# Causal masks of the first attention of a decoder layer: a quarter of each mask moved into spare columns of the heads, the rest put on as 64-row products in four quarters of TensorE

## The chip, the cores and the metric

The kernel runs on one core of one Trainium2 chip. The time is the device time of one execution in microseconds (us); the median of several executions is compared. Engines are called as in the profile: PE (TensorE, matrix products), PEld (its weight loads), DVE (VectorE), ACT (ScalarE), POOL (GpSimd), SP (SyncE, which issues DMAs).

## The reference

The kernel computes one decoder layer for 4 sequences of 256 tokens of width 256. It has a differential attention with a causal mask ("the first attention"), an attention against a context, and a feed-forward block that has an attention of its own (16 heads, width 128) and a mixture of 8 experts, two for each token. Only the first attention matters here:

```python
causal = jnp.where(jnp.tril(jnp.ones((S, S), dtype=bool)), 0.0, -1e+30)
s1 = jnp.einsum('bhqd,bhkd->bhqk', q1, k1) * scale + causal      # 32 heads of width 8
s2 = jnp.einsum('bhqd,bhkd->bhqk', q2, k2) * scale + causal      # 32 heads, 8 groups of keys
a1, a2 = softmax(s1), softmax(s2)
attn = einsum(a1 - lam_full * a2, v) * (1 - LAMBDA_INIT)
```

A query must not see a later key: its score gets -1e30. Of a block of 128 queries by 128 keys on the diagonal, half is masked: a whole quarter (the first 64 queries against the last 64 keys) and two triangles, each in a block of 64 by 64 on the diagonal.

## The kernel before, in words

Five engine programs run beside each other and are tied by semaphores. All walk through one list, `ORDER`, written out by hand: its steps are (kind, sequence, step, number), kind "F" for the front of a sequence b (first attention and the attention against the context), "B" for its feed-forward attention and its routing, "M" for expert tiles. Each engine does its part of each step in the order of that list.

Heads of width 8 are packed into 64 rows. `qpack` and `kpack` hold for each token and head (a slot of `SLOT` = 64 columns) six groups of 8 columns with the high, middle and low bf16 parts of the rotated head, so that one bf16 product gives the scores nearly in full precision. Columns 48 to 50 of the queries take the negated maxima later (by DMA, from `mrow`), with 1.0 in those columns of the keys; columns 51 to 63 are zero in both. `pads` writes the zeros of `qpack` for sequences 2 and 3 (L1313), L1717 those of sequence 0 and L2042 those of sequence 1. The packed rows are filled by ACT and DVE (`pack`, `pack_queries`, `pack_keys`), turned by PE (L804) and evacuated to `QT` and `KT`, where one head takes 64 partitions and a pair of heads 128.

The scores are computed twice. First for the maxima: step "max" (24 for each sequence, `MAX_STEPS`) fills two PSUM banks with 1024 columns of scores, query by key, and DVE reduces them (`maxima1`, L1347). For the first tile of queries a step has 4 pairs of heads and 128 keys, for the second tile 2 pairs and 256 keys. Then, transposed, for the exponentials: for each of 8 groups g, "sTa" fills two double banks (keys 0 to 127, all queries), "sTb" one (keys 128 to 255, the second tile of queries), ACT takes the exponential of each (L1837), and "pv" multiplies them with the values (L904, L907). Products of one step alternate between the two halves of 64 rows (`half`, a = 0 or 1) and between its two banks, so that the halves work at the same time.

The mask comes last in each step, as two products more, one for each bank (L848, L878, L891): the stationary operand is the 128 by 128 identity, the moving operand `maskb` or `maskTb` (zero, and -1e30 beyond the diagonal), repeated over the 4 or 2 blocks of the diagonal in that bank. The result is added to the scores in PSUM. That makes 512 columns for each of the two products at 32 of the 96 "max" steps and at the 32 "sTb" steps, and 256 columns at the other 64 "max" steps and at the 64 halves of "sTa". The semaphore that tells DVE or ACT of the filled banks is raised by the second mask product.

PSUM has 8 banks; "max", "sTa" and "sTb" take pairs of banks in turn (three pairs in the first half of the order, two later), and PE waits until the earlier user of a pair has emptied it. In the first part of the order the maxima of sequence 1 lie between the attention steps of sequence 0, later the maxima of 2 and 3 lie beside the projections ("p3") of the feed-forward attention of an earlier sequence, and `attention13` mixes the first attention of sequences 2 and 3 with the feed-forward attention of sequences 0 and 1.

Of the kernel before, what the change touches and what calls it, by code (L numbers as in the profile page):

```python
# [9 lines left out]
P = 128  # L10
B, T, D = 4, 256, 256
TT, DT = T // P, D // P
H1, G1, HD1 = 32, 8, 8
REP1 = H1 // G1
PTN = 6
SLOT = 64
# [3 lines left out]
E, F = 8, 512  # L20
# [13 lines left out]
NEG = -1e30  # L34
# [6 lines left out]
BF16 = mybir.dt.bfloat16  # L41
# [363 lines left out]
def decoder_kernel(nc, x, xT, ctxT, w1qkv, w1o, lam, w2q, w2k, b2, nw, w3q, w3k, w3v, w3o, gate,  # L405
                   e1, e3, e2, rope1, rope3, out):
    ctx = ExitStack()
    with ctx:
        def sb(name, shape, dt=F32):
            return ctx.enter_context(nc.sbuf_tensor(name, shape, dt))  # L410
# [28 lines left out]
        identb = sb("identb", [P, P], BF16)  # L439
        maskb = sb("maskb", [P, P], BF16)  # L440
        maskTb = sb("maskTb", [P, P], BF16)
# [51 lines left out]
        def back_of(buffers, x):  # L493
# [5 lines left out]
        fronts = {"X": front_of(fx, fx_early[6], rt2X, *fx_early[3:6], fx_early[1], 1),  # L499
                  "Y": front_of(fy[1:], *fy_early[2:7], fy_early[8], TT)}  # L500
# [7 lines left out]
        def fr(b):  # L508
            return fronts[FRONT_SET[b]]
# [13 lines left out]
        zrow = sb("zrow", [P, DX])  # L523
        trib = sb("trib", [P, P], BF16)
        warmb = sb("warmb", [P, 512], BF16)
        onesb = sb("onesb", [P, P], BF16)
        e1024 = sb("e1024", [P, E])
        full8 = sb("full8", [P, E])
# [58 lines left out]
        pads_made = sem("pads_made")  # L587
        first_pads = sem("first_pads")
        late_pads = sem("late_pads")
# [5 lines left out]
        pool_step = sem("pool_step")  # L595
# [159 lines left out]
        def _(pe):  # L755
            mm = pe.matmul

            def fill(ins, name):
                ins.then_inc(banks.filled[banks.of(name)], 1)
# [60 lines left out]
            def turn_q(b, t):  # L820
# [3 lines left out]
                for s in range(2):  # L824
                    if s:
                        banks.wait_empty(pe, (b, "qt", t, s))
                    turn16((b, "qt", t, s), lambda j: fr(b).qpack[:, t, 32 * s + 2 * j:32 * s + 2 * j + 2, :].rearrange("p a c -> p (a c)"))

            def max_scores(b, n):

                F, name = fr(b), (b, "max", n)
                banks.wait_empty(pe, name)
                warm(name)
                if n == 0:
                    for t in range(TT):
                        banks.wait_emptied(pe, (b, "kt", t))
                        for i in range(2):
                            banks.wait_emptied(pe, (b, "qt", t, i))
                s, t, j0, pairs = MAX_STEPS[n]
                keys = P * (t + 1)  # L840
                o = two(banks.of(name)).rearrange("p (a j k) -> p a j k", a=2, k=keys)
                for j in range(j0, j0 + pairs):
                    for a in range(2):
                        half = slice(64 * a, 64 * a + 64)
                        mm(o[:, a, j - j0, :], F.QT[half, q_at(s, j), t * P:(t + 1) * P], F.KT[half, s * G1 + (j * 2) // REP1, 0:keys],  # L845
                           start=(j == j0), stop=True, skip_group_check=True)
                for a in range(2):
                    last = mm(o[:, a, :, keys - P:keys], identb[:], maskb[:].unsqueeze(1).broadcast_to([P, pairs, P]),  # L848
                              start=False, stop=True, skip_group_check=True)
                fill(last, name)  # L850

            def turn_maxima(b, half):
                F, name = fr(b), (b, "mx", half)
# [3 lines left out]
                for t in range(TT):  # L857
                    last = pe.transpose(two_bf16(banks.of(name))[0:96, t * P:(t + 1) * P], F.mpart[:, half, t].rearrange("p i h -> p (i h)"), identb[:])
                fill(last, name)

            mask2 = maskTb[:].unsqueeze(1).broadcast_to([P, 2, P])

            def scoresT(b, g):
                F = fr(b)
                banks.wait_empty(pe, (b, "exp", g, 0))
                warm((b, "exp", g, 0))
                if g % (G1 // 2) == 0:
                    pe.wait_ge(ld_mx, 96 * (2 * b + g // (G1 // 2) + 1))
                for s in range(2):
                    name = (b, "exp", g, s)  # L870
                    if s:
                        banks.wait_empty(pe, name)
                    o = two(banks.of(name)).rearrange("p (a j q) -> p a j q", a=2, q=T)
                    for a in range(2):
                        half = slice(64 * a, 64 * a + 64)
                        mm(o[:, a], F.KT[half, s * G1 + g, 0:P], F.QT[half, q_at(s, 2 * g):q_at(s, 2 * g) + 2, :], start=True, stop=True)
                    for a in range(2):
                        last = mm(o[:, a, :, 0:P], identb[:], mask2, start=False, stop=True, skip_group_check=True)  # L878
                    fill(last, name)

            def scoresT_second(b, g):
                F, name = fr(b), (b, "exp", g, 2)
                banks.wait_empty(pe, name)
                o = two(banks.of(name)).rearrange("p (a s j q) -> p a s j q", a=2, s=2, j=2)
                for s in range(2):
                    for a in range(2):
                        half = slice(64 * a, 64 * a + 64)
                        mm(o[:, a, s], F.KT[half, s * G1 + g, P:T], F.QT[half, q_at(s, 2 * g):q_at(s, 2 * g) + 2, P:T], start=(s == 0), stop=True,
                           skip_group_check=True)
                for a in range(2):  # L890
                    last = mm(o[:, a].rearrange("p s j q -> p (s j) q"), identb[:], maskTb[:].unsqueeze(1).broadcast_to([P, 4, P]),  # L891
                              start=False, stop=True, skip_group_check=True)
                fill(last, name)

            def values1(b, g):
                F, name = fr(b), (b, "pv", g)
# [346 lines left out]
            for t in range(NT):  # L1243
                pe.wait_ge(ld_yg[t], 16)
                for j in range(TOPK):
                    last = mm(one(t)[:, 0:D], dg[:, t, j, :], yg[:, t, j, :], start=False, stop=(j == TOPK - 1))
# [3 lines left out]
        def _(dve):  # L1250
            v = nc.vector
# [29 lines left out]
            def pack_keys(b, t):  # L1281
                F = fr(b)
                if t:
                    banks.wait_filled(dve, (b, "kt", 0))
                elif b:
                    banks.wait_filled(dve, (b - 1, "kt", 1))
                dve.wait_ge(low1, b * TT + t + 1)
                for a in range(2):
                    for slots, src in (((0, 3, 5), F.hib), ((1, 4), F.midb), ((2,), F.lob)):
                        for sl in slots:  # L1290
                            last = v.tensor_copy(F.kpack[:, :, a, sl * 8:sl * 8 + 8], src[:, t, 512:640].rearrange("p (h d) -> p h d", d=HD1))
                last.then_inc(packed_k2 if t else packed_k, 1)

            def pack_queries(b, t):
# [11 lines left out]
                dve.wait_ge(low1, b * TT + t + 1)  # L1306
                pack_q(5, 1, F.lob).then_inc(packed_q, 1)

            def pads(b):

                F = fr(b)
                banks.wait_filled(dve, (b - 1, "pv", G1 - 1))
                v.memset(F.qpack[:, :, :, 48:SLOT], 0.0).then_inc(late_pads, 1)  # L1313
                v.tensor_copy(F.Vx[:, :, :, 0:HD1], early_values[:].rearrange("p t (g d) -> p t g d", d=HD1))

            def sum_first(t):
# [397 lines left out]

            v.memset(warmb[:], 0.0).then_inc(warmb_made, 1)

            v.memset(fr(0).qpack[:, :, :, 48:SLOT], 0.0).then_inc(first_pads, 1)  # L1717
            for x in "YX":
                F = fronts[x]
                v.memset(F.kpack[:], 0.0)  # L1720
# [23 lines left out]
            for i in range(NE, NTILE):  # L1744
# [5 lines left out]
                if E + 1 < i - NE < E + 2 + NT:  # L1750
                    t = i - NE - (E + 2)
# [24 lines left out]
        def _(act):  # L1776
            a_ = nc.scalar
# [24 lines left out]
            def pack(b, t):  # L1802

                F = fr(b)
                if b > 1:
                    act.wait_ge(late_pads, b - 1)
                elif b == 0:
                    act.wait_ge(first_pads, 1)
                elif t == 0:
                    act.wait_ge(pads_made, 1)  # L1810

                def pack_q(lo, k, src):
                    return a_.copy(F.qpack[:, t, :, lo * 8:(lo + k) * 8].rearrange("p h (c d) -> p h c d", c=k),
                                   src[:, t, 0:512].rearrange("p (h d) -> p h d", d=HD1).unsqueeze(2).broadcast_to([P, 64, k, HD1]))

                act.wait_ge(mid1, b * TT + t + 1)
                pack_q(0, 3, F.hib)
                pack_q(3, 2, F.midb)
                act.wait_ge(low1, b * TT + t + 1)
                keys = packed_keys(b, t)  # L1820
                if b < 2:
                    for a in range(2):
                        for slots, src in (((0, 3, 5), F.hib), ((1, 4), F.midb), ((2,), F.lob)):
                            for sl in slots:
                                last = a_.copy(keys[:, :, a, sl * 8:sl * 8 + 8], src[:, t, 512:640].rearrange("p (h d) -> p h d", d=HD1))
                    last.then_inc(packed_k if b else packed_k2, 1)
                pack_q(5, 1, F.lob).then_inc(packed_q if b == 1 else packed_q2, 1)
# [180 lines left out]
        def _(pool):  # L2008
# [30 lines left out]
            p_.memset(full8[:, 0:1], -1.0)  # L2039
            pool.wait_ge(pool_step, 2)  # L2040
            p_.tensor_copy(identb[:], ident[:]).then_inc(consts_made, 1)
            p_.memset(fronts["X"].qpack[:, :, :, 48:SLOT], 0.0).then_inc(pads_made, 1)  # L2042

            def split1(b, t):

# [146 lines left out]
```

## Time and profile before

| | |
|---|---|
| median of 3 runs | 832.57 us (826.34 to 833.49) |
| the profiled execution's own time | 830.91 us |
| its span in the profile | 829.2 us |
| mean granted TensorE clock | 0.961 of full speed |
| PE busy | 721.2 us, 87% of the span |
| DVE, ACT, POOL busy | 479.8, 353.6, 276.8 us |

The profile shows one execution. Busy time is the time in which an engine had at least one instruction under way; for PE it includes the time in which a product drains. The chain of waits follows the work that ended last back through what released it, so that its pieces add up to the span. The clock is that granted to PE, as a share of 2.4 GHz.

### The profile page before, as it was taken

What the parts mean: (1) busy time and instruction counts of PE and PEld (TensorE: products, weight loads), DVE (VectorE), ACT (ScalarE), POOL (GpSimd) and SP (SyncE); (2) the same over time, 40 slices, a digit from 0 to 9 for tenths busy, and PEclk for the clock granted to TensorE, in tenths of its full rate; (3) what the DMA queues carried; (4) which work ended last, traced back from release to release, by engine and by line L of the source; (5) the groups of instructions that cost most, each with busy time, mean ns of one, the idle gap of its engine ahead of it and who ended that gap; (6) DMA issues with size and microseconds to landing.
All of it is one profiled execution on the core that took longest, in us unless ns stands there. A gap on an engine that the chain in (4) does not pass through costs nothing.

```text
span 829.2 us, 12712 instructions
## 1 busy us (share of the span) xinstructions
PE 721.2 (87%) x4618; PEld 483.2 (58%) x4621; DVE 479.8 (58%) x1124; ACT 353.6 (43%) x719; POOL 276.8 (33%) x284
## 2 busy tenths in 40 slices
PE   9869788888878997989699989789889899899995
PEld 4524233336544555866345558578778675788883
DVE  7778666457656546556575342665563426974422
ACT  4465333566235564423345622346653104643331
POOL 2220000223442243234622312547553325543221
PEclk9979999999999999999799999999999799999999
DMA  9930003030000000000000000600004711111104
GB/s 245 234 78 1 10 4 152 3 115 14 2 9 2 3 2 1 1 14 1 29 1 4 1 1 1 228 27 1 1 1 153 249 30 59 58 52 52 39 33 159
DMA packets 31261, 42.86 MB, mean 52 GB/s; under 512 B 3744, under 2 KB 22944, under 8 KB 30944
## 3 DMA queue, kind: packets, MB, share of 16 engines
q1 hardware_dynamic: 28080, 33.51, 13.7%
q0 software_dynamic: 2976, 8.17, 3.1%
q8 instruction: 39, 0.64, 0.3%
q10 hardware_dynamic: 144, 0.36, 0.1%
q14 instruction: 22, 0.18, 0.1%
HBM read 27.00 MB, written 14.63 MB: 50 GB/s over the span
## 4 chain that ended last, share of the span: by engine, by line
PE 60%; DVE 24%; ACT 7%; issue 5%; DMA 2%; SPq 1%; POOL 1%; DVEq 0%; ACTq 0%
DVE negmX L1347 6%; PE psK L1175 4%; PE psK L1064 3%; PE psA L904 3%; PE psK L1002 2%; PE psS L780 2%; PE psS L1207 2%; PE psS L1064 2%; PE psS L1209 2%; PE psS L1208 2%; PE psS L848 2%; PE psK L1046 2%; PE psS L1002 2%; PE psS L804 2%; PE psA L1064 2%
## 5 line engine op out<-in xcount | busy, mean ns | idle before, releaser
L1347 DVE TENSOR_REDUCE negmX<-psS 128x4 f32<-128x1024 f32 (+1 forms) x62 | 74.5, 1219 | 23.6 <-PE psS L848 23.1
L1837 ACT ACTIVATE PTX<-psS 128x1024 f32<-128x1024 f32 x66 | 66.3, 1034 | 30.7 <-PE psS L878 27.4
L1919 ACT ACTIVATE P3Y<-psK,mx3Y 128x128 f32<-128x128 f32 x96 | 39.1, 420 | 67.7 <-DVE mx3Y L1533 67.7
L2071 POOL TENSOR_TENSOR rbY<-rbY,rope3s 128x512 f32<-128x512 f32 x30 | 38.7, 1289 | 86.8 <-ACT rbY L1907 86.6
L2079 POOL TENSOR_TENSOR rc3Y<-sm3Y,neg 128x4 f32<-128x4 f32 x24 | 24.3, 1014 | 121.2 <-ACT P3Y L1919 115.4
L2048 POOL TENSOR_TENSOR rt1X<-rt1X,acc 128x640 f32<-128x640 f32 x6 | 9.2, 1541 | 141.7 <-DVE acc L1274 141.7
L845 PE MATMUL psS<-KTX,QTX 64*128 64x128 bf16 (+1 forms) x332 | 25.2, 253 | 20.0 <-DVE negmX L1347 14.2
L2075 POOL TENSOR_TENSOR QK3Y<-raY,rbY 128x512 f32<-128x512 f32 x30 | 39.2, 1305 | 9.6 <-DVE raY L1516 6.1
L2101 POOL DMA_INDIRECT xg<-xs_dram,gidx x23 | 27.5, 1197 | 39.0 <-DVE xel L1695 33.1
L848 PE MATMUL psS<-maskb,identb 128*128 128x256 bf16 (+1 forms) x156 | 38.9, 333 | 0.0
L1002 PE MATMUL psK<-nTY,wq 128*128 128x256 f32 x144 | 37.2, 405 | 0.7 <-DVE total L1584 0.4
L2107 POOL DMA_INDIRECT y_dram<-ysb,yslot x23 | 23.7, 1029 | 41.5 <-ACT ysb L1969 37.2
L1175 PE MATMUL psK<-ew,hT 128*128 x152 | 35.9, 380 | 0.9 <-ACT hT L1962 0.9
L1705 DVE TENSOR_TENSOR hid<-sil,psS 128x512 f32<-128x512 f32 x19 | 13.0, 686 | 37.0 <-PE psS L1209 36.1
L845 PEld LDWEIGHTS psS<-KTX,QTX 64*128 64x128 bf16 x332 | 9.8, 96 | 40.1 <-DVE negmX L1347 21.2
L1002 PEld LDWEIGHTS psK<-nTY,wq 128*128 128x128 f32 x144 | 28.7, 205 | 5.5 <-DVE total L1584 0.6
L1384 DVE COPY OTX<-psA 128x512 f32<-128x512 f32 x24 | 16.6, 690 | 24.3 <-PE psA L907 24.3
L1209 PE MATMUL psS<-ew,xeh 128*128 x76 | 30.1, 396 | 0.0
L1175 PEld LDWEIGHTS psK<-ew,hT 128*128 128x128 f32 x152 | 27.5, 190 | 4.1 <-issue 1.1
L1516 DVE TENSOR_TENSOR raY<-psK,rope3s 128x512 f32<-128x512 f32 x22 | 15.1, 688 | 25.2 <-ACT rbY L1907 25.2
L1906 ACT COPY rbY<-psK 64x512 f32<-64x512 f32 x22 | 12.8, 582 | 39.2 <-PE psK L1002 39.1
L1018 PE MATMUL psK<-QK3Y 128*128 128x256 f32 x96 | 29.1, 386 | 0.0
(521 smaller groups left out, 1910.4 us busy)
## 6 DMA issues: line engine op xcount, KB each, us to landing
ew<-in_e SPq DMA_DIRECT2D x24, 512.0 KB, 6.9
xs_dram<-zrow SPq DMA_DIRECT2D x1, 8256.0 KB, 41.2
wq<-in_w3q SPq DMA_DIRECT2D x1, 2048.0 KB, 10.2
wo<-in_w3o SPq DMA_DIRECT2D x1, 2048.0 KB, 8.2
yg<-y_dram SPq DMA_DIRECT2D x8, 256.0 KB, 4.6
out<-acc SPq DMA_DIRECT2D x8, 128.0 KB, 1.7
xTsX<-in_xT SPq DMA_DIRECT2D x3, 256.0 KB, 4.2
xsX<-in_x SPq DMA_DIRECT2D x3, 256.0 KB, 2.6
```

The lines of the kernel that those rows point to most:

```text
L845: mm(o[:, a, j - j0, :], F.QT[half, q_at(s, j), t * P:(t + 1) * P], F.KT[half, s * G1 + (j * 2) // REP1, 0:keys], start=(j == j0), stop=Tr ...
L848: last = mm(o[:, a, :, keys - P:keys], identb[:], maskb[:].unsqueeze(1).broadcast_to([P, pairs, P]), start=False, stop=True, skip_group_ch ...
L1002: last = mm(one(banks.of(name))[:, a * T:(a + 1) * T], w[:, k, n * P:(n + 1) * P], bk(b).nT[:, k, :], start=(k == 0), stop=(k == DT - 1))
L1018: mm(o[a][:, P:384], q[:, P:T], k[:, :], start=False, stop=True, skip_group_check=True)
L1064: last = mm(one(banks.of(name))[:, 0:D], bk(b).QK3[:, G3 + h, t * P:(t + 1) * P], wo3[:, h, :], start=(h == 0), stop=(h == H3 - 1))
L1175: last = mm(o[:, 0:D], hT[:, i % 2, f * P:(f + 1) * P], w[:, 2048 + f * D:2048 + (f + 1) * D], start=(f == 0), stop=(f == FT - 1))
L1209: last = mm(o, xeh[:, i % 2, rows], wl[:, lo + k * F:lo + (k + 1) * F], start=False, stop=(k == DT - 1))
L1347: empty(v.tensor_reduce(fr(b).negm[:, half, t, :, s, j:j + pairs], two(banks.of(name)).rearrange("p (a j k) -> p a j k", a=2, j=pairs), AX ...
L1837: empty(a_.activation(F.PT[:, (3 * g + c) % PTN, :], two(banks.of(name)), ACT.Exp, scale=HD1 ** -0.5), name)
L1919: ins = a_.activation(S.P3[:, i, a, lo:hi], scores[:, lo:hi], ACT.Exp, bias=S.mx3[:, i, 2 * t + k:2 * t + k + 1], accum_out=S.sm3[:, i, 2 ...
L2071: p_.tensor_tensor(S.rb[:, i], S.rb[:, i], rope3s[:, 1, :].unsqueeze(1).broadcast_to([P, 2, T]), ALU.mult)\
L2075: p_.tensor_tensor(S.QK3[:, 2 * n:2 * n + 2, :], S.ra[:, i], S.rb[:, i], ALU.add).then_inc(summed3[b], 1)
```

## The change

Columns 51 and 52 of each slot, zero before, now carry the masked quarter. In the keys, column 51 + t holds 1.0 for the last 64 tokens of tile t (constant `upper`, copied into `kpack` each time that keys are packed); in the queries, column 51 + t holds -1e30 for the first 64 tokens of tile t. Their product adds -1e30 in the score products themselves. The products with the identity then only put on the two triangles of each diagonal block: for each of the two banks two products of 64 rows by 64 columns, of a quarter of TensorE each, in place of one of 128 by 128.

```diff
+        upper = sb("upper", [P, TT, TT], BF16)
...
+            def triangles(blocks, mask, n):
+                for a, o in enumerate(blocks):
+                    for h in range(2):
+                        own, at = slice(64 * h, 64 * h + 64), slice(64 * (a ^ h), 64 * (a ^ h) + 64)
+                        last = mm(o[own, :, own], identb[at, at], mask[at, at].unsqueeze(1).broadcast_to([64, n, 64]), start=False, stop=True,
+                                  skip_group_check=True)
+                return last
...   (max_scores; scoresT and scoresT_second alike, with maskTb and 2 or 4 blocks)
-                for a in range(2):
-                    last = mm(o[:, a, :, keys - P:keys], identb[:], maskb[:].unsqueeze(1).broadcast_to([P, pairs, P]),
-                              start=False, stop=True, skip_group_check=True)
-                fill(last, name)
+                fill(triangles([o[:, a, :, keys - P:keys] for a in range(2)], maskb, pairs), name)
...   (pack_keys on DVE, before its copies; the same copy ahead of those of pack on ACT for sequences 0 and 1)
+                v.tensor_copy(F.kpack[:, :, :, 51:53], upper[:, t, :].unsqueeze(1).unsqueeze(1).broadcast_to([P, 2 * G1, 2, TT]))
...   (DVE)
+            def query_pads(F, made):
+                v.memset(F.qpack[:, :, :, 48:51], 0.0)
+                v.memset(F.qpack[:, :, :, 53:SLOT], 0.0)
+                link(v.memset(F.qpack[:, :, :, 51:53], 0.0))
+                for t in range(TT):
+                    last = v.memset(F.qpack[0:64, t, :, 51 + t:52 + t], NEG)
+                last.then_inc(made, 1)
...   (pads)
-                v.memset(F.qpack[:, :, :, 48:SLOT], 0.0).then_inc(late_pads, 1)
+                query_pads(F, late_pads)
...   (DVE, at the start)
-            v.memset(fr(0).qpack[:, :, :, 48:SLOT], 0.0).then_inc(first_pads, 1)
+            v.memset(upper[0:64, :, :], 0.0)
+            for t in range(TT):
+                v.memset(upper[64:P, t, t:t + 1], 1.0)
+                last = v.memset(upper[64:P, t, 1 - t:2 - t], 0.0)
+            link(last)
+            query_pads(fr(0), first_pads)
...   (POOL, at the start)
-            p_.memset(fronts["X"].qpack[:, :, :, 48:SLOT], 0.0).then_inc(pads_made, 1)
+            q = fronts["X"].qpack
+            p_.memset(q[:, :, :, 48:SLOT], 0.0).then_inc(pool_step, 1)
+            pool.wait_ge(pool_step, 4)
+            for t in range(TT):
+                last = p_.memset(q[0:64, t, :, 51 + t:52 + t], NEG)
+            last.then_inc(pads_made, 1)
```

`own` is the half of the output's partitions (and columns within each block), `at` the half of the rows that the identity and the mask come from. For the four products of a step, (a, h) = (0, 0), (0, 1), (1, 0), (1, 1), the rows are those of halves 0, 1, 1, 0 and the output partitions those of halves 0, 1, 0, 1; the first two write the first bank, the last two the second.

## Rows read from the trace of the kernel before

**Rows 1.** The page, busy time of each engine (share) xinstructions.
```profile
PE 721.2 (87%) x4618; PEld 483.2 (58%) x4621; DVE 479.8 (58%) x1124; ACT 353.6 (43%) x719; POOL 276.8 (33%) x284
```
**Rows 2.** The page, the chain of waits: its shares by engine.
```profile
PE 60%; DVE 24%; ACT 7%; issue 5%; DMA 2%; SPq 1%; POOL 1%; DVEq 0%; ACTq 0%
```
**Rows 3.** Stretches: from:to, length, PE, PEld, DVE, ACT, POOL busy, clock, DMA, GB/s.
```profile
28.30:70.00 41.70, 31.83 (x277) 15.86 (x274) 34.17 (x39) 20.12 (x42) 8.72 (x6) 0.88 0.53 111
70.00:135.00 65.00, 55.82 (x473) 21.14 (x470) 44.68 (x82) 27.32 (x31) 0.00 (x0) 0.95 0.05 18
245.00:322.00 77.00, 70.26 (x533) 38.50 (x533) 40.67 (x82) 43.66 (x105) 26.24 (x29) 1.00 0.01 2
408.00:482.00 74.00, 68.64 (x519) 36.41 (x518) 38.24 (x74) 41.14 (x101) 24.40 (x27) 0.95 0.02 6
```
**Rows 4.** The chain of waits in order of time: start, length, what (x instructions).
```profile
28.39 0.54 PE psK L848 x2
...
462.42 0.54 PE psS L891 x2
```
**Rows 5.** The chain of waits again, masks of 256 columns.
```profile
111.93 0.33 PE psK L878 x2
...
475.07 0.33 PE psS L878 x2
```
**Rows 6.** Timeline of PE: start, length, instructions; the next row's start ends a step.
```profile
87.02 0.61 PE L891 MATMUL psS<-maskTb,identb 128*128 128x512 bf16 x2
87.55 1.06 PE L904 MATMUL psA<-PTY,VxY 128*32 128x512 f32 x8
...
88.98 0.40 PE L845 MATMUL psS<-KTX,QTX 64*128 64x128 bf16 x8
89.31 0.60 PE L848 MATMUL psS<-maskb,identb 128*128 128x512 bf16 x2
89.75 0.60 PE L918 MATMUL psA<-ident,OTY 128*128 128x128 f32 x4
90.28 0.39 PE L845 MATMUL psK<-KTX,QTX 64*128 64x256 bf16 x4
90.61 0.39 PE L848 MATMUL psK<-maskb,identb 128*128 128x256 bf16 x2
90.84 0.38 PE L798 MATMUL psA<-q2TX 128*128 128x256 f32 x1
```
**Rows 7.** The chain of waits: four column groups at once, and whole-array products.
```profile
105.77 1.00 PE psA L904 x8
...
184.77 1.91 PE psK L987 x4
```
**Rows 8.** Line 845: weight loads and their duration (ns min/median/max).
```profile
L845 PEld LDWEIGHTS psS<-KTX,QTX x332: 92/94/148, 73.3 to 439.0; 64*128 64x128 bf16 x166
```
**Rows 9.** Timeline of DVE, start of the kernel.
```profile
1.34 0.91 DVE L1717 MEMSET qpackY<- 128x1024 uint32 x1 [0.16 <-issue]
4.00 0.14 DVE L1722 MEMSET kpackY<- 128x96 bf16 x1
9.21 0.82 DVE L1271 TENSOR_TENSOR rt1Y<-psS,rope1s 128x640 f32<-128x640 f32 x1 [3.01 <-PE psS L780]
```
**Rows 10.** The chain of waits at `pads` of sequence 2, and the turn after that of 3.
```profile
192.22 0.91 DVE qpackX L1313
...
331.21 1.41 PE psS L804 x16
```
**Rows 11.** The chain of waits at the packing of keys.
```profile
50.42 2.40 ACT kpackX L1825 x12
...
59.30 2.40 ACT kpackX L1825 x12
...
326.05 2.33 DVE kpackX L1291 x10
```
**Rows 12.** Stretches ahead of and in a fall of the clock (columns as in rows 3).
```profile
92.40:95.80 3.40, 1.48 (x12) 0.44 (x10) 2.76 (x3) 1.83 (x6) 0.00 (x0) 1.00 0.00 0
95.90:99.30 3.40, 3.34 (x18) 0.79 (x22) 0.00 (x0) 1.94 (x3) 0.00 (x0) 0.50 0.00 0
```

More of the change, by code:

```diff
@@ L859, in turn_maxima @@
                 fill(last, name)
-            mask2 = maskTb[:].unsqueeze(1).broadcast_to([P, 2, P])
             def scoresT(b, g):
@@ L876, in scoresT @@
                         mm(o[:, a], F.KT[half, s * G1 + g, 0:P], F.QT[half, q_at(s, 2 * g):q_at(s, 2 * g) + 2, :], start=True, stop=True)
-                    for a in range(2):
-                        last = mm(o[:, a, :, 0:P], identb[:], mask2, start=False, stop=True, skip_group_check=True)
-                    fill(last, name)
+                    fill(triangles([o[:, a, :, 0:P] for a in range(2)], maskTb, 2), name)
             def scoresT_second(b, g):
@@ L889, in scoresT_second @@
                            skip_group_check=True)
[L890 to L893, printed above, removed]
+                fill(triangles([o[:, a].rearrange("p s j q -> p (s j) q") for a in range(2)], maskTb, 4), name)
             def values1(b, g):
@@ L1821, in pack @@
                 if b < 2:
+                    a_.copy(keys[:, :, :, 51:53], upper[:, t, :].unsqueeze(1).unsqueeze(1).broadcast_to([P, 2 * G1, 2, TT]))
                     for a in range(2):
```

## The prediction

> **What bounds the kernel now.** I began with the page: PE is busy 87% of the span, no other engine over 58% [rows 1], and of the chain of waits 60% is PE and 24% DVE [rows 2]. So time taken from PE counts, but only where the chain runs through it. The stretches show where the first attention lies [rows 3]. From 28 to 70 us (maxima of sequence 0) PE is busy 31.8 of 41.7 us and DVE 34.2: DVE sets the pace. From 70 to 135 (attention of 0, maxima of 1) it is PE 55.8 of 65 against DVE 44.7, and in the two stretches of `attention13`, 245 to 322 and 408 to 482, PE 70.3 of 77 and 68.6 of 74, with DVE and ACT little over half: there PE sets it. After 482 the change touches nothing.
>
> Then I read the chain in order of time and counted the pieces on the three mask lines. It has 43 pieces of 0.54 us (mask pairs of 512 columns a product, the first and the last in [rows 4]) and 46 of 0.33 (256 columns) [rows 5], of 192 pairs in all: 43 x 0.54 + 46 x 0.33 = 38.4 us of the chain, nearly all in the PE-bound stretches, next to nothing where DVE reduces maxima. The other 103 pairs are hidden already.
>
> **What a mask pair costs.** The timeline [rows 6] gives it from its start to the start of the next step. 512 columns: 0.53 before the column-split products (87.02 to 87.55), 0.44 before a whole-array one (89.31 to 89.75). 256 columns: 0.23 before a whole-array product (90.61 to 90.84), 0.33 in the chain before a 64-row one [rows 5]. So a product streams 256 columns in 0.115, and a change of the array's split costs 0.10 more. Before the mask there is one such change in every case (64-row scores, then whole-array masks), after it only if the next product isn't whole-array.
>
> **The new masks.** Four products per step in place of two, each of 64 rows by 64 columns, streaming 256 or 128 columns. The trace has no such quarter. It has products in two row halves: eight of 128 columns take 0.33 with the change of split (88.98 to 89.31), so 0.23 for what would be 8 x 0.057 = 0.46 one after the other [rows 6]. It has them in four column groups: eight of 512 fp32 columns end in 1.00, where four of that size on the whole array take 1.91 [rows 7]. So both splits work side by side. I take it that their combination does too, all four quarters at once, with 0.02 for their issue: 0.115 + 0.02 + 0.10 = 0.23 for four blocks and 0.057 + 0.02 + 0.10 = 0.18 for two. Bounds: all at once with nothing for issue below, strictly one after the other above (a rival).
>
> Against 0.54 and 0.33 that saves 0.31 and 0.15. But a change of split now follows every mask: where the next product is a whole-array one (by the written order about a quarter of the pairs) the saving is 0.44 - 0.23 = 0.21 and 0.23 - 0.18 = 0.05. Means: 0.29 and 0.13. On the chain 43 x 0.29 + 46 x 0.13 = 18.5 us.
>
> Not all of it stays. In 70 to 135 the chain alternates between PE and DVE's reductions, which wait for the mask and whose banks PE waits for; shortening the PE pieces shortens that loop too, and the path along PE alone carries even more masks. What shrinks the gain is DVE, busy 44.7 of 65 us, and the turn of the banks. I keep 80%, as PE is over nine tenths busy in two of the three stretches: 14.8 us. Bounds: 50%, were DVE at once as late as PE, and 100%.
>
> **What is added.** `pads`, for sequences 2 and 3, on DVE. Now one memset of 2048 bf16, written as 1024 words in 0.91 us [rows 9, 10]. After: 384, 1408 and 256 elements in runs of 3, 11 and 2, a wait, and two of 64 elements. The nearest row is a memset in runs of 3: 96 elements in 0.14 us [rows 9], with a fixed 0.04 some 1.04 ns an element. 2048 x 1.04 ns + 5 x 0.04 + 0.15 for the wait = 2.5, so +1.6 each; at the speed of the old memset (0.45 ns an element) it would be 1.3, +0.4. I take +1.6. For sequence 2 it lies on the chain (192.22), in front of the evacuation of the keys and of the packing of queries on DVE, and ACT's packing waits for it as well: the whole 1.6 counts. For sequence 3 the chain goes through PE's turn of the keys (331.21 to 332.62) beside it, so the old memset is just covered and the longer one isn't; PE has feed-forward products to do, and I count 1.0.
>
> The copy of `upper` into `kpack`, eight times: twelve copies on ACT take 2.40 and ten on DVE 2.33, with a pause, on the chain [rows 11]. One copy more is 0.2 on ACT, twice, and 0.1 on DVE: 0.5. The other packings lie beside warm-up products or feed-forward work; without that cover 0.1 to 0.3 each.
>
> The start costs nothing: DVE waits 3.01 us for PE before its first product at 9.21 [rows 9] and gets five tiny memsets (0.1 each) and the 1.6. If that cover were short, sequence 0 would start late by the rest. POOL's two small memsets and its wait come last in its list of constants, and the first user, ACT's packing of sequence 1, ends at 50 us [rows 11]. The score products keep their shape, since they have run over all 64 rows before. No DMA is added or moved. PE gets 384 more products and as many loads; at 0.23 for eight of each [rows 6] issue isn't what limits.
>
> Sum: + 1.6 + 1.0 + 0.5 = 3.1.
>
> **The clock.** Before the fall at 95.9 PE was busy 1.48 of 3.40 us, and then ran 3.40 us at 0.50 of full speed, 1.2 GHz [rows 12]. The change thins PE's work in just such places. A fall like this costs half its length when PE is the bound, 1.7 us. I count one more: 1.7; below nothing, above one in each of the seven stretches with masks.
>
> **Total**: 14.8 - 3.1 - 1.7 = 10.0 us. The profiled execution took 830.9 us (span 829.2), so it would take 820.9; that execution is 1.7 under the median shown, on which I give the forecast: 832.6 - 10.0 = 822.6, rounded to 822.
>
> **Rivals.**
>
> *One after the other in a bank (0.14).* In all 64-row products of before, the two halves of rows write different banks. In the new order the first two products use different rows and the same bank, and so do the last two. If that isn't possible at once, a pair takes 4 x 0.115 + 0.10 = 0.56 or 4 x 0.057 + 0.10 = 0.33: nothing is saved, the new changes of split cost a quarter of 89 x 0.10 = 2.2, and with the 3.1 added it is 838. For it: no row shows the case. Against: they write different halves of the partitions, and column groups do share a bank in the "pv" products. The Trainium skill, TensorEngine Tiling (Array Packing), Gotcha 1: PSUM Pressure, says that different row tiles cannot access the same PSUM bank at the same time; taken to the letter it is this rival.
>
> *Two at a time (0.10).* 2 x 0.115 + 0.12 = 0.35 and 2 x 0.057 + 0.12 = 0.23 save 0.19 and 0.10, less 0.10 at a quarter of them: 43 x 0.17 + 46 x 0.08 = 11.0, 80% is 8.8, less 4.8 is 4.0: 828.6.
>
> *The weight loads come into the open (0.06), slower.* Four loads per step instead of two, into small tiles. A 64-row load takes 94 ns [rows 8] and lies under the stream today. If each quarter must wait for its own, a step takes 4 x (0.115 + 0.094) + 0.10 = 0.94 or 4 x (0.057 + 0.094) + 0.10 = 0.70, 0.4 more at 89 places: + 35, some 870. It decides from about 15 ns per product beyond the serial case: 89 x 0.06 + 3.1 = 8.4 us, 1% slower. Against: in the column groups and row halves the loads of the next products are hidden. The Trainium skill, TensorE: Matmul & The Clock Gate, LDWEIGHTS (loading the stationary operand), puts a load at its columns over 1.2, here some 53 ns; by that figure as an estimate this case would come to about 855.
>
> *The clock (0.05).* More falls than one: with five, 829; with eleven or more it is slower than before by over 1%. For: 95% and 88% mean clock in two stretches [rows 3]. Against: in `attention13` PE stays over eight tenths busy.
>
> *DVE takes over (0.03).* At 50% kept, 9.3 - 4.8 = 4.5: 828. Here falls too that the PE pieces on the chain only pass to other waits, so that the masks shrink in the trace and the step length doesn't.
>
> **Chances.** About 1% (8.3 us) is what a measurement here can tell from no change. The forecast's own case has 0.62: of that 0.50 faster by over 1% and 0.12 within, as its 10 us shrink below 8.3 with dear pads or a second fall. Two at a time: 0.03 faster, 0.07 within. One after the other: 0.10 within, 0.04 slower. Weight loads: 0.06 slower. Clock: 0.03 within, 0.02 slower. DVE: 0.01 faster, 0.02 within. Sum: 0.54, 0.34, 0.12. The low end of the range is all 18.5 kept, cheap pads (0.9 for all that is added) and no fall: 815, less 3 because runs of one kernel lie up to 7 us apart here. The high end takes in two at a time, DVE and some falls, and stops at 834, short of the serial case and the loads (0.20).
>
> **What would show it.** Right: the mask lines with products of 128 and 256 columns, the four of a step starting within 0.03 us; 0.23 and 0.18 us from the first to the next step; PE's busy time down by some 30 us. Starts 0.1 apart with 256 columns are the serial case, and gaps beyond that the loads. `pads` should take 2.5 us of DVE. Stretch 245 to 322 should shrink by 4 to 5 us and 70 to 135 by about 5, 28 to 70 by nothing. More pieces at 0.5 clock are the fourth rival. The forecast is wrong if the masks shrink as said and these stretches don't.

## The result and the profile after

The changed kernel takes 841.53 us (median of 4 runs, 839.57 to 847.98) against 832.66 before: ratio 1.0141, with a 95% interval of 1.0085 to 1.0198. It is slower, where 822 and a range of 812 to 834 were forecast. In the means and clocks of the table further down, a run that lies over 1.5% above the fastest of its kernel is left out (one each of e2, e6 and e11).

The quarters themselves did what was said of them. The timeline of PE in the changed kernel (start, length, engine, line, tiles, rows*columns of the array in use, partitions x elements, x instructions; L836 are the mask products):

```profile
103.48 0.39 PE L856 MATMUL psK<-KTX,QTX 64*128 64x256 bf16 x4
103.80 0.25 PE L836 MATMUL psK<-maskb,identb 64*64 64x128 bf16 x4
103.98 0.39 PE L882 MATMUL psS<-QTY,KTY 64*128 64x512 bf16 x2
104.30 0.25 PE L836 MATMUL psS<-maskTb,identb 64*64 64x128 bf16 x4
...
106.57 0.40 PE L856 MATMUL psK<-KTX,QTX 64*128 64x128 bf16 x8 [1.51 <-DVE negmX L1358]
106.90 0.30 PE L836 MATMUL psK<-maskb,identb 64*64 64x256 bf16 x4
107.13 0.39 PE L892 MATMUL psS<-QTY,KTY 64*128 64x256 bf16 x4
107.45 0.30 PE L836 MATMUL psS<-maskTb,identb 64*64 64x256 bf16 x4
107.69 1.06 PE L905 MATMUL psA<-PTY,VxY 128*32 128x512 f32 x8
```

Four products of 128 columns, each 240 ns long, are over 0.25 us after the first began, so they run at the same time; the next step starts after 0.18 us (103.80 to 103.98), where one after the other would have taken 0.33, and after 0.23 or 0.24 with 256 columns (106.90 to 107.13, 107.45 to 107.69). Forecast were 0.18 and 0.23; before it was 0.33 [rows 5] and 0.53 [rows 6].

What came out otherwise is TensorE's clock. The busy times and the granted clock of the changed kernel's page (the clock in 40 slices, tenths of full speed):

```profile
PE 715.4 (85%) x5002; PEld 493.9 (59%) x5005; DVE 482.9 (58%) x1146; ACT 353.6 (42%) x722; POOL 275.6 (33%) x286
...
PEclk9967899989976999899869999899999889999999
...
PE 55%; DVE 25%; ACT 9%; issue 6%; DMA 2%; SPq 2%; POOL 1%; DVEq 0%; ACTq 0%
```

The shorter masks should have taken 30 us from PE's 721 [rows 1], and PE lost 6: many of the other products are longer now. The mean granted clock of this execution is 0.923, it was 0.961. At its low level, 1.2 GHz, PE spends 129 us in 20 stretches, before 64 us in 12. I cut both profiles at the same pieces of work: the end of the first and of the 24th reduction of maxima, of the last exponential of sequence 0, and for sequence 2 the 60th reduction and the last exponential. First the kernel before, then the changed one (columns as in [rows 3]):

```profile
30.20:70.90 40.70, 30.83 (x275) 15.80 (x274) 33.81 (x38) 20.96 (x43) 8.72 (x6) 0.87 0.49 103
70.90:131.20 60.30, 51.12 (x421) 18.48 (x419) 40.46 (x73) 26.48 (x31) 0.00 (x0) 0.94 0.02 5
239.30:320.60 81.30, 72.02 (x544) 40.22 (x544) 42.78 (x88) 45.59 (x109) 28.49 (x29) 1.00 0.01 2
```

```profile
29.70:74.40 44.70, 31.89 (x318) 18.76 (x317) 33.90 (x39) 21.55 (x45) 8.65 (x6) 0.69 0.50 103
74.40:129.40 55.00, 43.12 (x512) 17.93 (x511) 40.02 (x73) 26.15 (x31) 0.00 (x0) 0.94 0.02 5
241.20:328.30 87.10, 76.66 (x622) 44.29 (x621) 43.19 (x90) 45.52 (x109) 28.44 (x29) 0.88 0.01 2
```

Where the clock is the same on both sides (0.94), the stretch is 5.3 us shorter, as forecast. Where it fell, from 0.87 to 0.69 and from 1.00 to 0.88, the stretch is 4.0 and 5.8 us longer, though it holds fewer columns of masks. The work between these stretches (131 to 239 us before, 129 to 241 after) is 3.7 us longer, at 0.91 in place of 0.97. The part behind the last exponential of sequence 3 takes 346.6 us before and 347.0 after: what was lost was lost in the part that holds masks. What PE did ahead of two of those falls, and then in them:

```profile
44.20:47.60 3.40, 1.78 (x30) 0.80 (x31) 3.40 (x4) 0.72 (x1) 2.56 (x2) 1.00 1.07 200
47.60:71.50 23.90, 15.92 (x158) 10.09 (x158) 15.54 (x17) 17.33 (x37) 1.65 (x2) 0.50 0.11 28
245.60:249.00 3.40, 1.53 (x10) 0.83 (x8) 1.49 (x3) 0.48 (x1) 3.19 (x3) 1.00 0.06 14
249.00:262.70 13.70, 11.36 (x88) 5.19 (x89) 6.16 (x6) 6.62 (x13) 3.20 (x4) 0.50 0.01 1
```

PE was busy 1.78 and 1.53 of 3.40 us ahead, with DVE setting the pace in the first case. It then stayed at half clock for 23.9 and 13.7 us, though it was busy for 15.9 and 11.4 us of them. In the chain of waits this reads, for a projection and the turn of keys of sequence 1 (first before, then after; the projection fell into a shorter fall that lies ahead of these):

```profile
39.13 2.65 PE psK L780 x8
...
61.83 1.07 PE psS L804 x16
```

```profile
38.53 3.77 PE psK L781 x8
...
62.63 1.88 PE psS L805 x16
```

The same 16 products, 1.07 us before and 1.88 after.

### The profile page after: what moved, and what is told of

The parts are those of the page before. It is cut to its first block, busy times and chain, and to the rows that moved or that the text cites. A ratio compares the mean times of both kernels' runs of the same rounds, so it can differ in the third digit from the quotient of the medians.

```text
span 838.7 us, 13507 instructions
## 1 busy us (share of the span) xinstructions
PE 715.4 (85%) x5002; PEld 493.9 (59%) x5005; DVE 482.9 (58%) x1146; ACT 353.6 (42%) x722; POOL 275.6 (33%) x286
## 4 chain that ended last, share of the span: by engine, by line
PE 55%; DVE 25%; ACT 9%; issue 6%; DMA 2%; SPq 2%; POOL 1%; DVEq 0%; ACTq 0%
DVE negmX L1358 6%; PE psK L1176 4%; PE psK L1065 3%; PE psK L1003 3%; PE psA L905 3%; ACT P3Y L1936 2%; PE psS L781 2%; PE psS L1208 2%; PE psS L805 2%; PE psS L1210 2%; PE psS L1065 2%; PE psS L1209 2%; PE psK L1047 2%; PE psA L1065 2%; PE psS L836 2%
## 5 line engine op out<-in xcount | busy, mean ns | idle before, releaser
L856 PE MATMUL psS<-KTX,QTX 64*128 64x128 bf16 (+1 forms) x332 | 27.2, 269 | 24.0 <-DVE negmX L1358 18.2
L1003 PE MATMUL psK<-nTY,wq 128*128 128x256 f32 x144 | 39.0, 421 | 0.7 <-DVE raY L1527 0.3
L1019 PE MATMUL psK<-QK3Y 128*128 128x256 f32 x96 | 31.2, 410 | 0.0
L1065 PE MATMUL psK<-wo,QK3Y 128*128 128x256 f32 x128 | 30.5, 394 | 0.0
```

The source lines that it names most:

```text
L1003: last = mm(one(banks.of(name))[:, a * T:(a + 1) * T], w[:, k, n * P:(n + 1) * P], bk(b).nT[:, k, :], start=(k == 0), stop=(k == DT - 1))
L1019: mm(o[a][:, P:384], q[:, P:T], k[:, :], start=False, stop=True, skip_group_check=True)
L1065: last = mm(one(banks.of(name))[:, 0:D], bk(b).QK3[:, G3 + h, t * P:(t + 1) * P], wo3[:, h, :], start=(h == 0), stop=(h == H3 - 1))
```

## The experiments

**What a unit of clock costs.** The kernel before was run beside each experiment, 79 times in all, and each run lists its mean granted clock. The runs go from 825.9 us at 0.969 to 835.4 at 0.957; a line through them has 558 us per unit of clock (correlation -0.91; 1.0 us is left unexplained). So in one and the same kernel 0.01 of mean clock goes with 5.6 us. The line is what I use to put every kernel at the clock of before. Most kernels of the table lie below the clocks at which it was measured; lines through their own runs (ten or more each) have 375 to 770 us per unit, and 507 with all kernels but the one before taken together, so the last column is uncertain by about a third of what it corrects:

| kernel | median us | ratio to before (95%) | mean clock, runs | mean at clock 0.963, against before |
|---|---|---|---|---|
| the change | 841.5 | 1.0141 (1.0085 to 1.0198) | 0.922 | -10.3 us |
| e1, columns and pads, whole-array masks | 833.0 | 1.0038 (1.0006 to 1.0069) | 0.963 | +3.1 |
| e2, quarters alone | 840.4 | 1.0119 (1.0080 to 1.0158) | 0.923 | -12.3 |
| e3, whole-array masks, a quarter of the columns | 833.0 | 1.0047 (1.0015 to 1.0080) | 0.925 | -18.4 |
| e4, no masks | 825.2 | 0.9943 (0.9911 to 0.9976) | 0.922 | -27.4 |
| e5, the change, filled | 845.1 | 1.0161 (1.0093 to 1.0230) | 0.934 | -1.8 |
| e6, before, filled | 833.3 | 1.0029 (0.9996 to 1.0062) | 0.970 | +6.6 |
| e7, the change, quarters twice | 847.3 | 1.0209 (1.0141 to 1.0276) | 0.927 | -3.1 |
| e8, the change, filled at `ot` too | 839.3 | 1.0127 (1.0050 to 1.0203) | 0.941 | -1.7 |
| e9, mixed | 833.7 | 1.0044 (1.0015 to 1.0074) | 0.946 | -6.0 |
| e10, mixed and filled | 838.6 | 1.0093 (1.0061 to 1.0125) | 0.939 | -5.3 |
| e11, the change, short pads | 836.8 | 1.0079 (1.0046 to 1.0112) | 0.926 | -13.7 |
| e12, before, filled late | 828.0 | 0.9977 (0.9950 to 1.0004) | 0.966 | -0.2 |

The last column is the mean of the runs plus 558 x (their mean clock - 0.963), less the mean of before: worked out, and not measured at that clock.

The chain of waits gives the price of the clock a second way. Before, some 40 us of the PE pieces on the chain lie at half clock, in the changed kernel some 80 us. At full clock they would take half of that at best, so the clock costs up to 20 us more than before. Taken from the profiled spans in the same way, the change is left 10 us under the kernel before, e2 12, e3 16 and e4 24 (the column has 10.3, 12.3, 18.4 and 27.4). These are estimates from one profile each.

**e1, the additions alone**

```diff
 def triangles(blocks, mask, n):
-    for a, o in enumerate(blocks):
-        for h in range(2): ...      (the four products of 64 by 64)
+    for o in blocks:
+        last = mm(o, identb[:], mask[:].unsqueeze(1).broadcast_to([P, n, P]), start=False, stop=True, ...)
```

> The change with the mask products as before (two of 128 by 128 with 512 or 256 columns); the spare columns, the longer pads and the copies of `upper` stay, so the quarter gets -1e30 twice. Clock theory (the change is slower because a thinner PE is granted half its clock for 129 us in place of 64): PE's work is that of before, so the mean clock comes back to about 0.96 and the time is 832.6 plus the additions, 833 to 836. Rival, the additions cost it (pads, copies, their waits): then they must have eaten the 15 us that the masks gave and 9 us more, and without the shorter masks this kernel takes about 856.

The clock is back at 0.963, and the additions cost 0.4%, 3.1 us. The rival that the pads and copies made the change slow is out.

**e2, the quarters alone**

```diff
 (the kernel before, with the change's triangles in all three places; no query_pads, no upper)
+fill(triangles([o[:, a, :, keys - P:keys] for a in range(2)], maskb, pairs), name)
```

> The kernel before with the triangles as quarter products, and no spare columns, no longer pads and no copies; the masked quarter of each diagonal block is left unmasked. Clock theory: clock about 0.92 and 836 to 840, the time of the change less the additions of 1 to 3 us. Rival, the additions: 832.6 - 15 = 818.

1.0119 at clock 0.923: the slowdown comes with the shorter masks and nothing else. The wrong scores that e2, e3 and e4 compute don't change how long the routed part takes: behind the last exponential of sequence 3 their profiles have 344.6, 344.0 and 346.3 us, against 346.6 before.

**e3, as short, but on the whole array**

```diff
+for o in blocks:
+    last = mm(o[:, 0, 0:32 * n], identb[:], mask[:, 0:32 * n], start=False, stop=True, skip_group_check=True)
```

> The kernel before with each mask product on the whole array, as before, but of a quarter of the columns (128 in place of 512, 64 in place of 256), so that the pair streams as long as the four quarters do; the other blocks of the mask are left out, and no columns or pads are added. If what lowers the clock is only how much of the time PE works, this is like the quarters alone: clock 0.92, 836 to 840. If it is the form of the quarters (a quarter of the array for each product), the clock stays at about 0.96 and the time is 818 to 822.

The single profiled execution has 0.942, but the ten runs have a mean of 0.925, against 0.923 with quarters. So the form does nothing that shows to the clock; the expectation's first case holds for the clock and not for the time, which is 833.0 and not 836 to 840. The difference, 6.1 us at equal clock, is on the path. Timelines of e3 and of e2 at full clock, the mask that had 512 columns, followed by a product on the whole array:

```profile
106.11 0.28 PE L833 MATMUL psS<-maskb,identb 128*128 128x128 bf16 x2
106.24 0.61 PE L917 MATMUL psA<-ident,OTY 128*128 128x128 f32 x4
```

```profile
109.35 0.30 PE L835 MATMUL psS<-maskb,identb 64*64 64x256 bf16 x4
109.58 0.66 PE L920 MATMUL psA<-ident,OTY 128*128 128x128 f32 x4
```

0.13 us against 0.23: the 0.10 of the change of split that quarters add. At a quarter of 89 places it accounts for some 2 of the 6 us; the rest I leave open.

**e4, no masks at all**

```diff
-for a in range(2):
-    last = mm(..., identb[:], ..., start=False, stop=True, ...)      (all three places; maskb, mask2 or maskTb)
```

> The kernel before with all mask products left out. By the path alone it loses 38 us of the chain, and at 80% kept takes about 802. Clock theory: the mean clock is at 0.92 or lower, and what the path gains is given back: 822 to 835.

With all mask products gone the kernel is 0.6% faster, not the 3.7% of the path. The clock is 0.922. So no cheaper mask can be expected to bring much here, as long as the time freed on PE stays idle.

**e5 and e6, idle time filled with products of zeros**

```diff
+WARM.update({(0, "max", n): 2 for n in range(2, NMAX)})
+WARM.update({(b, "max", n): 1 for b in (2, 3) for n in range(1, NMAX // 2)})
```

> The whole change with products of zeros added (128 by 128 by 512, into the banks that the step then overwrites) at steps where DVE's reductions set the pace: two ahead of every maxima step of sequence 0 from the third on, one ahead of each of the first half of sequences 2 and 3. They do no useful work. Clock theory: the slow stretch of 27 us in the maxima of sequence 0 goes, the mean clock rises to about 0.95, and the time falls from 841 to 830 to 835 although PE has 14 us more to do. Rival, the path decides and the clock only goes along with it: 841 or up to 10 more.

> The kernel before with the same products of zeros at the same steps. Clock theory: half clock at 51 to 62 us is most of what can be won there, 1 to 4 us: 825 to 831. Rival, the path: 829 to 840.

`WARM` says how many products of zeros PE does ahead of a step. In the stretch of the maxima of sequence 0 the edit did what the clock theory says. The filled change, from its first to its 24th reduction:

```profile
29.40:71.20 41.80, 35.63 (x355) 17.42 (x354) 33.92 (x39) 20.83 (x45) 8.66 (x6) 0.92 0.53 112
```

The edit adds 44 products there, and the stretch is 2.9 us shorter than in the changed kernel (44.70 at clock 0.69). But the whole kernel got no faster: 845.1, where 830 to 835 was expected. The mean clock rose only to 0.934, other stretches fell as before or more (13 us of half clock in 71 to 127 us, where the change has 7), and at equal clock the zeros cost 8.5 us on the path. The half clock that went was mostly off the chain of waits: in this profile 87 us of the chain's PE pieces lie at half clock, against 80 in the change. The same edit on the kernel before gave 1.0029, with 6.6 us of path for 0.007 of clock. Both are misses for the expectation of the total, and both totals lie where the rival, that the path decides and the clock only goes along with it, had put them.

**e7, each quarter product twice**

```diff
+for _ in range(2):
     for a, o in enumerate(blocks):
         for h in range(2): ...
```

> The change with the four quarter products of each step issued a second time (masked scores get -1e30 twice), so that PE streams twice as long in them, 0.11 or 0.05 us more a step. By the path alone: 841 + 89 x 0.08 = 848. Clock theory: PE works longer in the same places and a part of the slow time goes: 835 to 842, clock 0.93 to 0.95.

847.3, the path's figure: at equal clock it is 7.2 us more than the change, for the 7.1 worked out (89 x 0.08). The clock hardly rose (0.927 against 0.922, four runs each). A miss for the clock theory's expectation, and what the path alone would give: a little more streaming in the same places did not bring the clock back.

**e8, filled ahead of the output's turns too**

```diff
+WARM.update({(b, "ot", g): 1 for b in range(B) for g in range(G1)})
```

> As the filled version of the change, with one product of zeros more ahead of each turn of the attention's output (32 of them), where PE waits for DVE's copy at times, also in the stretches of the first attention mixed with the feed-forward attention, which have 21 and 16 us of half clock in the change. Clock theory: mean clock about 0.96, 825 to 833. Rival: 32 x 0.3 = 10 us more than without them.

Clock 0.941 and 839.3: between the two expectations. Against the filled change the products cost nothing that shows.

**e9, e10, quarters only where they shorten the path**

```diff
 (e11's pads, and in max_scores)
+triangles([...], maskb, pairs, whole=(b != 1))      # whole-array masks in the maxima of 0, 2 and 3
 (e10 also)
+WARM.update({(0, "max", n): 1 for n in range(2, NMAX)})
```

> The change with quarters only where PE or the exponentials set the pace (all exponential steps, and the maxima of sequence 1), and whole-array masks in the maxima of 0, 2 and 3, which DVE paces; `pads` writes its zeros in one memset and then the two of 64 elements. By the clock theory, with 566 us for the whole unit of mean clock (the slope of 44 runs of the kernel before): the path gains about 9 less 2 of additions, and the clock of about 0.935 costs 16: 836 to 840, under the change by 3 to 6. If only the form of the maxima steps mattered: 826.

> The mixed version with one product of zeros ahead of each maxima step of sequence 0 from the third on. Clock theory: 1 to 3 us under the mixed version, as the stretch from 30 to 71 us loses its half-clock time. Rival: nothing gained or up to 5 us lost on the path.

The mixed version is at 1.0044, clear of the change's interval and under the 836 to 840 expected, so the expectation missed on the good side. Its profile, in the stretches between the same pieces of work:

```profile
29.60:70.60 41.00, 30.61 (x275) 15.82 (x274) 33.95 (x39) 21.24 (x45) 8.66 (x6) 0.88 0.53 113
70.60:125.40 54.80, 42.93 (x513) 18.03 (x511) 40.05 (x73) 26.45 (x31) 0.00 (x0) 0.94 0.02 6
238.00:320.40 82.40, 70.75 (x593) 41.58 (x593) 43.04 (x89) 45.56 (x109) 28.46 (x29) 0.98 0.01 2
```

In the first, paced by DVE, clock (0.88) and length (41.0) are those of the kernel before: the shorter masks had brought nothing there and cost 17 us more of half clock. The second keeps its 5.5 us. The comparison that isolates the form of these masks is e9 with e11, which has the same pads and quarters everywhere: with more work for PE, e9 is 3.1 us faster on the means (standard error 1.4), at clock 0.946 against 0.926. With the zeros added (e10) it is 4.3 us slower, against the expectation.

**e11, short pads**

```diff
-v.memset(F.qpack[:, :, :, 48:51], 0.0)
-v.memset(F.qpack[:, :, :, 53:SLOT], 0.0)
-link(v.memset(F.qpack[:, :, :, 51:53], 0.0))
+link(v.memset(F.qpack[:, :, :, 48:SLOT], 0.0))
```

> The change with the zeros of `pads` in one memset (0.91 us on DVE in place of 0.38 + 1.23 + 0.27). The three longer `pads` took 3.0 us each in place of 1.0. Both theories: 1 to 3 us under the change, unless the clock moves: 838 to 841.

836.8, 1.0079, just under the 838 to 841 expected; at equal clock 3.4 us under the change, with intervals that overlap.

**e12, the kernel before, filled late**

```diff
+WARM[(2, "lg", 0)] = 4
```

> The kernel before with four products of zeros (0.9 us) ahead of the gate's products of sequence 2, where PE waits 1.06 us for DVE and 13.6 us of half clock follow (652 to 666 us). Nothing of the masks is touched. Clock theory: that stretch shrinks, mean clock up by 0.004 to 0.008, 2 to 4 us faster than before. Rival: no change or 0.5 us slower.

0.9977, interval 0.9950 to 1.0004: in the direction of the clock theory, and not clear of no change. The part after the last exponential of sequence 3, which the edit touches, first of before, then of e12:

```profile
482.60:829.10 346.50, 306.57 (x1563) 249.88 (x1564) 178.11 (x481) 127.63 (x308) 143.25 (x139) 0.97 0.20 68
```

```profile
481.30:824.50 343.20, 304.81 (x1568) 248.05 (x1568) 178.11 (x481) 127.44 (x309) 142.03 (x139) 0.98 0.21 69
```

3.3 us shorter, with 7.6 us less of half clock. The fall from 652 us on, at which the edit was aimed, is gone in this profile (clock 1.00 from 640 to 670 us). But in e1's profile, which leaves that place alone, it is 3.4 us long and not 13.7, so one pair of profiles doesn't show that the zeros did it.

No version that applies the whole mask is shown to beat both kernels. That shorter masks lower the clock is shown by e1 to e4. That the lower clock costs the time rests on the runs of one and the same kernel, on the chain of waits and on the stretches. Given back as whole-array masks, PE's work also gave time back (e1 is 9.6 us under the change on the means, e9 3.1 us under e11). Added as products that do nothing useful (e5 to e8, e10, e12) it made no kernel faster by more than the noise, so how to win the time back stays open.

## Why the prediction was wrong

*What bounds the kernel.* Right: the chain ran through the masks as read. At equal clock the kernel without masks is 27 us faster, where 38 x 0.8 = 30 was the reading.

*The new masks.* Right in size (0.18 and 0.23) and in their overlap, so three rivals fell at once. Their weight loads took 103 ns each (median of L836), not the 53 of the prediction's estimate, and stayed hidden all the same. The first two quarters work in different rows on the same bank, at the same time; the rule of the Trainium skill, TensorEngine Tiling (Array Packing), Gotcha 1, taken to the letter, isn't borne out where the two write different halves of the partitions: the four products take 0.18 us and not 0.33.

*14.8 us kept.* Near enough: e2 gives 12.3 at equal clock, the change 10.3 + 3.1 = 13.4.

*3.1 us added.* e1 measured 3.1. In it `pads` was somewhat undersized; the changed kernel's timeline of DVE:

```profile
192.33 0.38 DVE L1313 MEMSET qpackX<- 128x384 bf16 x1 [0.20 <-PE psA L919]
192.93 1.23 DVE L1314 MEMSET qpackX<- 128x1408 bf16 x1 [0.22 <-issue]
194.47 0.27 DVE L1315 MEMSET qpackX<- 128x256 bf16 x1 [0.31 <-issue]
195.04 0.11 DVE L1317 MEMSET qpackX<- 64x64 bf16 x1 [0.29 <-DVE qpackX L1315]
195.07 0.42 DVE L1325 COPY VxX<-early_values 128x128 f32<-128x128 f32 x1
195.32 0.11 DVE L1317 MEMSET qpackX<- 64x64 bf16 x1
195.35 1.20 DVE L1345 COPY KTX<-psS 128x2048 bf16<-128x2048 bf16 x1
```

3.0 us from the first memset to the evacuation, not 2.5. The five memsets take 2.1 us, as forecast; the gaps of 0.2 to 0.3 ahead of the second, third and fourth add 0.8, where 0.35 had been put for waits and fixed parts. At the start the cover held, but barely: DVE's first product waits 0.35 us in place of 3.01 [rows 9]:

```profile
9.02 0.82 DVE L1272 TENSOR_TENSOR rt1Y<-psS,rope1s 128x640 f32<-128x640 f32 x1 [0.35 <-PE psS L781]
```

*The clock, 1.7 us.* This is the step that failed. I priced one more fall of 3.4 us, from a single pair of rows [rows 12]. There were eight more, and, which I had not thought of at all, long ones: PE stayed at half clock for 23.9 us in one case. The mean clock of the runs went from 0.963 to 0.922, and 0.041 x 558 = 23 us. The path gained 10.3 at equal clock, where 11.7 (14.8 - 3.1) was forecast; -10.3 + 23 = 12.7 us on the means of the runs (842.7 against 829.9; the medians told first, 841.5 against 832.7, come from 4 runs each). The split is as uncertain as the slope; the chain of waits puts the clock at up to 20 us.

*The rivals and their chances.* The fourth rival was the one. The paced stretch that it named (28 to 70 us) got 4.0 us longer, and `attention13`, which it held to be safe, 5.8. It had 0.05, and I let it end over 1% slower only from eleven falls on, by counting each alike. The sum was off too: at 1.7 each, seven falls use up the 14.8 - 3.1 = 11.7, and 1% slower takes twelve. The evidence was in the rows: in the stretches paced by DVE or by a mix of waits the clock was already at 0.88 and 0.95 [rows 3]. The argument against it, that PE stays busy in `attention13`, read the mean of the stretch; the fall at 249 us comes at its start, where PE waits for the maxima to land. The chain of waits of the changed kernel there:

```profile
247.69 1.85 DMA QTX<-mrowX
249.53 0.14 issue
249.67 0.61 PE psS L882 x2
```

And what follows runs at half clock: 0.61 us for a pair of products that takes 0.32 at full (103.98 to 104.30).

The Trainium skill, TensorE: Matmul & The Clock Gate, Part 1, says that the half clock is the default state and that PE's activity releases it. The traces here agree in so far as there are 64 us of half clock with the masks and 129 with the cheap ones; e7, with more streaming and no higher clock, doesn't show it.

## What to carry to other kernels

Where the granted clock is under 1.0 in the stretches that a change thins, PE time saved is not time saved: price the clock as a term of its own, by the slope of time against mean clock over repeated runs of the kernel before (here 5.6 us per 0.01), and ask which stretches will have PE idle. Be slow to shorten PE's work where another engine sets the pace: in the maxima of sequence 0 it brought nothing and went with more half clock, and putting it back there and in the maxima of 2 and 3 made the kernel 3.1 us faster. A first test is cheap: the kernel without the work in question at all was only 0.6% faster here. Products of zeros in idle time are no sure cure: they raised the clock where they stood, and not the speed of the kernel.

## What the hardware showed that I had not expected

- 38 us of products taken off the chain of PE come back as some 27 us at equal clock (worked out) and 5 us in fact (e4).
- Idle time filled in one stretch raised the clock there from 0.69 to 0.92 and not the time of the whole (e5, e10). Which falls elsewhere come from it, and which just from a shift of the work in time, stays open.
- Four quarter products into two banks start within 10 ns of each other, and a change of the array's split costs 0.10 us there too (0.23 in place of e3's 0.13).
